# Cross attention scores of a whole sequence in four row tiles, masked keys, norms on ScalarE

### Which function is being tuned?

```python
x = x + _L0_attn_ref(_layernorm(x), ...)
x = x + _L0_xattn_ref(_layernorm(x), ctx_1024, ctx_1024, mask, w_q, w_k, w_v, w_o)   # "project"
x = x + _L0_ffn_ref(_layernorm(x), ...)
x = x + _L1_attn_ref(_layernorm(x), ...)
x = x + _L1_xattn_ref(ctx_1024, ctx_1024, _layernorm(x), mask, W_out, b_out)         # "plain"
x = x + _L1_ffn_ref(_layernorm(x), ...)

def _L0_xattn_ref(q, k, v, mask, w_q, w_k, w_v, w_o):
    Q, K, V = proj(q, w_q), proj(k, w_k), proj(v, w_v)        # B, 16 heads, S, 16
    scores = jnp.einsum('bqhd,bkhd->bhqk', Q, K) / math.sqrt(D_K)
    scores = jnp.where(mask == 0, jnp.float32(-1000000000.0), scores)
    x = jnp.einsum('bhqk,bhkd->bqhd', jax.nn.softmax(scores, axis=-1), V)
    return x.transpose(0, 2, 1, 3).reshape(B, S, D) @ w_o.T

def _layernorm(x, axis=-1, eps=1e-05):
    return (x - mean(x)) / jnp.sqrt(var(x) + eps)
```

### What does the change do?

- Scores are made for a whole sequence in one step, S0 and S1 in place of S0 to S3. There are four row tiles of 32 rows, one bank for each, and the stationary operand is the queries, unmasked. The moving operand is the keys in two copies side by side, each with the rows of one of the two heads of a tile set to zero, 256 columns.
- The queries are copied once, not four times; the keys are copied twice, not once.
- The scores have one set of four banks in place of two sets of two: S of one sequence waits for the last X of the sequence ahead of it.
- The norms (LN2, and LN4 in "project") go from VectorE to ScalarE, as scale times input plus shift. The shift is the negated mean, made on VectorE, times the reciprocal deviation, multiplied on GpSimd.
- Both lists of steps have a new order.

```diff
@@ TensorE
-                    if name in ("S0", "S1", "S2", "S3"):
-                        g = int(name[1])
-                        b = g // 2
-                        if g == 0:
+                    if name in ("S0", "S1"):
+                        b = int(name[1])
+                        if b == 0:
                             wait(pe, s_q, U.nth())
                             wait(pe, s_k, U.nth())
-                        wait(pe, s_less, U.nth(4 * GH, GH * (g - 1) - 1))
-                        for kk in range(4):
-                            for j in range(2):
-                                rows, cols = slice(64 * j, 64 * j + 64), slice(P * b, P * b + P)
-                                mm = nc.tensor.matmul(s_ps[g % 2][j][:, P * kk:P * kk + P], qT[u][rows, kk, g % 2, cols], kT[u][rows, g % 2, cols],
-                                                      start=True, stop=True)
+                        wait(pe, s_less, U.nth(4 * GH, 2 * GH * b - 1))
+                        for c in range(DC):
+                            for i in range(P // TILE):
+                                rows = slice(TILE * i, TILE * i + TILE)
+                                mm = nc.tensor.matmul(s_ps[i][:, PER * P * c:PER * P * c + PER * P], qT[u][rows, c, P * b:P * b + P],
+                                                      kT[u][rows, c, b, :, :].rearrange("p e k -> p (e k)"), start=True, stop=True)
                         mm.then_inc(s_scores, 1)
@@ ScalarE
-                        for mk in range(4):
-                            ins = nc.scalar.activation(flat(qT[u][:, mk, :, :]), m_ps[bank_of(src, U)][:, :], ACT.Copy, scale=qmask[:, mk:mk + 1])
-                        ins.then_inc(s_q, 1)
+                        nc.scalar.activation(flat(qT[u]), m_ps[bank_of(src, U)][:, :], ACT.Copy).then_inc(s_q, 1)
...
-                        nc.scalar.activation(flat(kT[u]), m_ps[bank_of(src, U)][:, :], ACT.Copy).then_inc(s_k, 1)
+                        for e in range(PER):
+                            ins = nc.scalar.activation(kT[u][:, :, :, e, :], m_ps[bank_of(src, U)][:, :].rearrange("p (c b k) -> p c b k", c=DC, b=2),
+                                                       ACT.Copy, scale=kmask[:, e:e + 1])
+                        ins.then_inc(s_k, 1)
+                    elif name == "LN2":
+                        wait(act, s_rstd, U.nth())
+                        wait(act, s_full["LNT"], U.nth(ago=1))
+                        for b in range(2):
+                            ins = nc.scalar.activation(xn[:, b, :], xs[u][:, b, :], ACT.Identity, scale=rstd[:, b:b + 1], bias=shift[:, b:b + 1])
+                        ins.then_inc(s_ln, 1)
@@ GpSimd
-                        nc.gpsimd.tensor_tensor(rstd[:, :], var[:, :], power[:, :], ALU.pow).then_inc(s_rstd, 1)
+                        nc.gpsimd.tensor_tensor(rstd[:, :], var[:, :], power[:, :], ALU.pow).then_inc(s_raised, 1)
+                        pool.wait_ge(s_raised, U.nth())
+                        nc.gpsimd.tensor_tensor(shift[:, :], negm[:, :], rstd[:, :], ALU.mult).then_inc(s_rstd, 1)
@@ VectorE
-                        if h == 0:
+                        if h == 0 and g % 2 == 0:
                             if g == 0:
                                 wait(dve, s_mkd, U.nth())
-                            hold(s_scores, U.nth(4, g))
+                            hold(s_scores, U.nth(2, g // 2))
...
+                        nc.vector.tensor_scalar(negm[:, :], mv[:, :, 0], -1.0, None, ALU.mult)
                         nc.vector.tensor_scalar_add(var[:, :], mv[:, :, 1], EPS).then_inc(s_var, 1)
...
-                    elif name == "LN2":
-                        wait(dve, s_rstd, U.nth())
-                        wait(dve, s_full["LNT"], U.nth(ago=1))
-                        for b in range(2):
-                            ins = nc.vector.tensor_scalar(xn[:, b, :], xs[u][:, b, :], mv[:, b, 0:1], rstd[:, b:b + 1],
-                                                          ALU.subtract, ALU.mult)
-                        ins.then_inc(s_ln, 1)
@@ the order in "plain" (that in "project" is new as well)
-        "E00-1 S2-1 B01-1 C13-2 OH0-2 X02-1 V2-2 ST0-3 OL0-2 QE X12-1 V3-2 MK T00-1 WO0-2 E10-1 C00-1 E01-1 CT B11-1 "
-        "T10-1 OR1-2 VE-1 B02-1 KE C10-1 LDR0-2 S3-1 B12-1 E11-1 T01-1 C01-1 X03-1 LDM+1 LDR1-2 E02-1 RS+1 X13-1 LDX+2 "
-        "LN2+1 S0 T11-1 C11-1 E12-1 ST1-3 V0-1 B03-1 XB0-2 X00 T02-1 S1 C02-1 T12-1 OH1-2 B13-1 X10 XO0-2 E03-1 C12-1 "
-        "OL1-2 V1-1 T03-1 X01 OR0-1 WO1-2 X11 E13-1 C03-1 B00 LNT+1 T13-1 LN1+2 XB1-2 B10 LDC+1 XO1-2"),
+        "B00-1 LN2 X10-1 E03-2 C12-2 WO1-3 B10-1 E13-2 LN1+1 T03-2 C03-2 X01-1 LNT T13-2 OH0-2 E00-1 OL0-2 C13-2 QE "
+        "XO1-3 X11-1 LDR0-2 V2-2 T00-1 XB0-2 V3-2 E10-1 C00-1 T10-1 B01-1 B11-1 S1-1 E01-1 C10-1 VE-1 OR1-2 X02-1 "
+        "LDX+2 T01-1 WO0-2 E11-1 RS+1 C01-1 X12-1 CT OH1-2 KE ST1-3 T11-1 C11-1 MK B02-1 V0-1 X03-1 XO0-2 X13-1 E02-1 "
+        "LDM+2 B12-1 V1-1 T02-1 E12-1 S0 OL1-2 LDC+1 OR0-1 B03-1 B13-1 LDR1-2 X00 ST0-2 C02-1 XB1-2 T12-1"),
```

More of the change, by code:

```diff
@@ L230, with cross_phase @@
     "project": (
[5 rows of a table removed]
[5 rows of a table added]
     "plain": (
[4 rows of a table removed]
[4 rows of a table added]
 }
-def cross_phase(nc, tag, kind, x_in, x_out, ctx_in, mask_in, ident, w, qmask, follow=None):
+def cross_phase(nc, tag, kind, x_in, x_out, ctx_in, mask_in, ident, w, kmask, follow=None):
     project = kind == "project"
@@ L305, in cross_phase @@
         power = sb("power", [P, 2])
-        qT = [sb(f"qT{u}", [P, 4, DC, 2 * P]) for u in range(2)]
-        kT = [sb(f"kT{u}", [P, DC, 2 * P]) for u in range(2)]
+        negm = sb("negm", [P, 2])
+        shift = sb("shift", [P, 2])
+        qT = [sb(f"qT{u}", [P, DC, 2 * P]) for u in range(2)]
+        kT = [sb(f"kT{u}", [P, DC, 2, PER, P]) for u in range(2)]
         cs = [sb(f"cs{u}", [P, 2, D]) for u in range(2)]
@@ L321, in cross_phase @@
         oT = [sb(f"oT_{part}", [P, OC, P]) for part in ("high", "low")]
-        s_ps = [[pb(f"s{g}{j}") for j in range(2)] for g in range(2)]
+        s_ps = [pb(f"s{i}") for i in range(P // TILE)]
         t_ps = pb("t")
@@ L341, in cross_phase @@
         s_xh, s_xl, s_ch, s_cl = sem("norm_highs_made"), sem("norm_lows_made"), sem("ctx_highs_made"), sem("ctx_lows_made")
-        s_q, s_k, s_v = sem("queries_masked"), sem("keys_copied"), sem("values_spread")
+        s_q, s_k, s_v = sem("queries_copied"), sem("keys_masked"), sem("values_spread")
         s_var, s_rstd, s_ln, s_mkd = sem("variances_made"), sem("rstd_made"), sem("norms_made"), sem("masks_converted")
@@ L349, in cross_phase @@
             stats3, mv3, var3, rstd3 = sb("stats3", [P, 2, 6]), sb("mv3", [P, 2, 2]), sb("var3", [P, 2]), sb("rstd3", [P, 2])
+            negm3, shift3, s_pow3 = sb("negm3", [P, 2]), sb("shift3", [P, 2]), sem("sum_powers_made")
             s_var3, s_rstd3, s_ln3, s_st3 = sem("sum_variances_made"), sem("sum_rstd_made"), sem("sum_norms_made"), sem("sum_norms_stored")
             s_t3, s_cx, s_lg, s_lb, s_stat3 = sem("sums_transposed"), sem("sums_copied"), sem("logits_made"), sem("logits_biased"), sem("sum_statistics_chain")
-        s_zero, s_one, s_pow = sem("value_zeros_set"), sem("ones_set"), sem("power_set")
+        s_zero, s_one, s_pow, s_raised = sem("value_zeros_set"), sem("ones_set"), sem("power_set"), sem("powers_made")
         s_stat, s_sinv, s_fence = sem("statistics_chain"), sem("sums_inverted"), sem("fence")
@@ L431, in emit @@
                         wait(pool, s_ln3, U.nth(ago=1))
-                        nc.gpsimd.tensor_tensor(rstd3[:, :], var3[:, :], power[:, :], ALU.pow).then_inc(s_rstd3, 1)
+                        nc.gpsimd.tensor_tensor(rstd3[:, :], var3[:, :], power[:, :], ALU.pow).then_inc(s_pow3, 1)
+                        pool.wait_ge(s_pow3, U.nth())
+                        nc.gpsimd.tensor_tensor(shift3[:, :], negm3[:, :], rstd3[:, :], ALU.mult).then_inc(s_rstd3, 1)
                     elif name in ("OL0", "OL1"):
@@ L601, in emit @@
                         wait(act, s_full[src], U.nth())
-                        nc.scalar.activation(flat(kT[u]), m_ps[bank_of(src, U)][:, :], ACT.Copy).then_inc(s_k, 1)
+                        for e in range(PER):
[8 more added lines that the diff above has]
+                        ins.then_inc(s_ln, 1)
+                    elif name == "LN4":
+                        wait(act, s_rstd3, U.nth())
+                        wait(act, s_t3, U.nth(ago=1))
+                        wait(act, s_st3, U.nth(ago=1) * 16)
+                        for b in range(2):
+                            ins = nc.scalar.activation(xn3[:, b, :], xout[b][:, :], ACT.Identity, scale=rstd3[:, b:b + 1], bias=shift3[:, b:b + 1])
+                        ins.then_inc(s_ln3, 1)
                     elif name == "VE" and project:
@@ L619, in emit @@
                         h, g = int(name[1]), int(name[2])
-                        if h == 0:
```

(27 more changed lines are left out.)

### What did one profiled run look like?

One profiled execution on the slowest core, in us unless ns is written; L12 is line 12 of the kernel. 1 busy time (PEld: TensorE's weight loads), 2 busy tenths in 40 slices (PEclk: granted clock), 3 DMA queues, 4 the chain that ended last, 5 costly groups with the idle time before them and its releaser, 6 DMA issues. The chain is left out here.

```text
span 4483.2 us, 113574 instructions
## 1 busy us (share of the span) xinstructions
PE 4207.0 (94%) x39303; PEld 3750.5 (84%) x39304; DVE 3053.5 (68%) x11449; ACT 2292.1 (51%) x5619; POOL 1393.5 (31%) x1494
## 2 busy tenths in 40 slices
PE   8999999999799999837999797999989999999999
PEld 7999999999688888726999696888778888888887
DVE  5555555555388888765554576999867777777776
ACT  4666555666466666502554454888743333333332
POOL 1222222222255555401443234888730000000000
PEclk9999999999899999856999898999989999999999
DMA  3000000000122222102442222222220000000000
GB/s 86 23 21 22 24 25 21 21 21 19 46 67 64 76 65 73 50 0 61 108 86 52 72 75 62 80 79 78 64 83 10 20 10 17 14 15 16 10 15 10
DMA packets 190436, 197.78 MB, mean 44 GB/s; under 512 B 18321, under 2 KB 180513, under 8 KB 189985
## 3 DMA queue, kind: packets, MB, share of 16 engines
q1 hardware_dynamic: 173024, 160.84, 11.9%
q0 software_dynamic: 17152, 33.57, 3.3%
HBM read 135.62 MB, written 58.72 MB: 43 GB/s over the span
## 5 line engine op out<-in xcount | busy, mean ns | idle before, releaser
L423 POOL TENSOR_TENSOR xattn_prob<-xattn_prob,xattn_nmax 128x512 f32<-128x512 f32 x512 | 533.5, 1053 | 338.2 <-DVE xattn_nmax L625 334.7
L625 DVE CUSTOM_DVE_ANT_0 xattn_prob<-xattn_s,xattn_maskadd 128x128 f32<-128x128 f32 x2048 | 454.7, 284 | 48.9 <-PE xattn_s L486 41.6
L2269 ACT ACTIVATE moe_hT<-moe_h 128x512 fp32r<-128x512 f32 x272 | 171.8, 632 | 521.8 <-DVE moe_h L2360 521.8
L586 ACT ACTIVATE xattn_probT<-xattn_t 128x512 f32<-128x512 f32 x512 | 305.7, 597 | 243.7 <-PE xattn_t L506 240.1
L1008 ACT ACTIVATE attn_prob<-attn_prob,attn_nmax 128x128 f32<-128x128 f32 x1024 | 397.1, 397 | 27.4 <-DVE attn_nmax L1084 27.4
L2375 DVE SCALAR_TENSOR_TENSOR moe_acc<-moe_d,moe_comb,moe_acc 128x256 f32<-128x256 f32 x960 | 396.8, 476 | 0.0
L880 POOL TENSOR_TENSOR attn_prob<-attn_prob,attn_rinv 128x512 f32<-128x512 f32 x256 | 259.7, 1040 | 417.8 <-DVE attn_rinv L1090 417.8
L506 PE MATMUL xattn_t<-ident,xattn_prob 128*128 128x128 f32 x2048 | 328.3, 283 | 5.0 <-ACT xattn_probT L586 4.6
L572 ACT ACTIVATE xattn_prob<-xattn_prob 128x512 f32<-128x512 f32 x512 | 322.0, 629 | 9.3 <-POOL xattn_prob L423 9.3
L2229 PE MATMUL moe_d<-moe_wdown_high,moe_hT 128*128 128x256 f32 x1088 | 314.0, 289 | 9.4 <-DVE moe_acc L2375 8.2
L2362 DVE TENSOR_TENSOR moe_hT_lo<-moe_h,moe_hT 128x512 fp32r<-128x512 f32 x272 | 188.4, 693 | 189.8 <-ACT moe_hT L2269 189.8
(11 more groups left out here) (354 smaller groups left out, 13025.1 us busy)
## 6 DMA issues: line engine op xcount, KB each, us to landing
xattn_cs<-ctx SPq DMA_DIRECT2D x64, 256.0 KB, 3.4
x_after_xattn<-xattn_xout SPq DMA_DIRECT2D x128, 128.0 KB, 2.1
expert_w_full<-L_ffn_W SPq DMA_DIRECT2D x16, 1024.0 KB, 6.6
attn_xs<-x SPq DMA_DIRECT2D x32, 256.0 KB, 2.7
attn_xres<-x SPq DMA_DIRECT2D x64, 128.0 KB, 2.1
x_after_attn<-attn_xout SPq DMA_DIRECT2D x64, 128.0 KB, 1.7
xattn_xs<-x_after_attn SPq DMA_DIRECT2D x32, 256.0 KB, 2.7
xattn_maskraw<-mask_Bx1xSxS_ik SPq DMA_DIRECT2D x64, 128.0 KB, 2.2
```

Of the source, the lines that this page charges most:

```text
L423: nc.gpsimd.tensor_tensor(prob[g][:, hs, :], prob[g][:, hs, :], nmax[g][:, hs].unsqueeze(2).to_broadcast([P, 4, P]), ALU.subtract).then_in ...
L586: nc.scalar.activation(probT[g % 2][h][:, :, :].rearrange("p h q -> p (h q)"), t_ps[:, :], ACT.Copy).then_inc(s_ptc, 1)
L625: nc.vector.tensor_tensor_reduce(out=prob[g][:, head, :], in0=s_ps[g % 2][head // 4][:, P * (head % 4):P * (head % 4) + P], in1=maskadd[u] ...
```

### What were the times without the change?

| what | value |
|---|---|
| median of 3 runs | 4483.92 us (4481.99 to 4485.91) |
| the profiled execution: its time, its span | 4484.88 us, 4483.2 us |
| mean granted clock of TensorE in it | 0.96 of full |
| busy over the span: TensorE, VectorE, ScalarE, GpSimd | 94%, 68%, 51%, 31% |
| scores on TensorE, both stages | 4096 passes, first start 1217.8 us, last 3228.8 us |
| GpSimd, small power of 128x2 (RS), 2800 to 3200 us | mean 0.70 us |

### Did it help?

Run time went down by 2.2%.

| | median | runs |
|---|---|---|
| before | 4482.95 us | 4481.38 to 4485.91, 4 runs |
| after | 4383.28 us | 4382.25 to 4386.92, 4 runs |
| ratio | 0.9776 | 95% interval 0.9764 to 0.9788 |

The kernel became 99.7 us, 2.2%, faster. The profiled executions have spans of 4483.2 and 4381.3 us, at the same mean granted clock of TensorE, 0.96.

A forecast was written before the change was run, and what follows sets the result against it. TensorE was taken to bound the stage with projections, TensorE and VectorE together the plain one. From 4484 us, 70 and 26 us were taken off, giving 4388 us, range 4350 to 4430, with chance 0.90 of faster.

The forecast's parts named there:

- TensorE bounds the stage with projections, and its gain comes through there: 70 us: Cross attention with projections: TensorE, busy 384.68 of 405 us, is the bound; 2.4 us a unit makes 77, counted as 70.
- The whole gain of that stage is TensorE's, and VectorE, rid of both norms, has slack: Stage with projections: the gain is TensorE's 2.4 us a unit; VectorE, busy 341.73 of 405 us, loses both norms.
- The new score step costs 0.9 to 1.0 us: Scores on TensorE: 16 passes of 256 columns in four tiles, estimated at twice the value product's 0.46 us, twice a unit.
- The plain stage gains 26 us, as TensorE falls to 12.5 us a unit, VectorE to 13.5 and the unit to 14.1: Plain cross attention, bound by TensorE and VectorE together: the unit falls from 14.9 us by 0.8, 26 us in all.
- GpSimd rises to 12.9 us a unit: Plain stage, GpSimd: its new product raises its work from 12.2 to 12.9 us a unit.
- A reciprocal and a product cover the refill of the single set of banks: Scores no longer double-buffered: a reciprocal and product of outputs between last read and next scores cover the refill.
- The way to end slower, row tiles that don't overlap,: Score passes in 32-row tiles run alone, about 0.21 us each, 6.8 us a unit, some 4610 us; slower had chance 0.06.

### Why was the prediction right in its sum, and where it was wrong?

The forecast was 4388 us, the measured time is 4383.28 us. A unit below is two sequences; each of the two cross attentions, the one with projections ("project") and the one without ("plain"), has 32 of them.

The main cause of the 99.7 us is that the scores hold TensorE half as long: one step of 16 passes took 1.09 us before and takes 1.08 us now with twice the columns in twice the row tiles, and a unit has two such steps in place of four, 2.2 us for 4.4. With these steps alone made twice over, everything else as in the new kernel, 1.7 us a unit came back and the time went to 4476.34 us, 93.1 us up. In "project", where TensorE was busy all of 400 us, this is a matter of TensorE's load: 46.5 us of the 79.0 that this stage had gained. In "plain" the same run cost 45.3 us where the change had gained only 16.8. TensorE was busy there for 378.18 of 400 us and VectorE waited 22.7 us for scores, so part of the 45.3 may be the longer refill of the single set of banks.

The shorter scores pay only together with the other two parts. With the norms alone put back on VectorE the new kernel lost 82.1 us, with the old order of steps it lost 216 us. Here the reasons that the forecast gave were too simple:

- *TensorE bounds the stage with projections, and its gain comes through there: 70 us.* It came, 79.0 us (672.1 to 593.1 us). TensorE was busy for 395.87 of 400 us before and 398.70 after, while the unit fell from 20.8 to 18.2 us.
- *The whole gain of that stage is TensorE's, and VectorE, rid of both norms, has slack.* The slack is there, 16.2 us of work in a unit of 18.2. But the forecast took TensorE's gain as independent of the norms, and this step failed. With only the norms put back on VectorE the new kernel took 4465.36 us, and this stage 48.2 us more: VectorE was then busy for 381.06 of 400 us, TensorE for 373.19. How near VectorE was before the change was hidden by the stretch that was read, 1500 to 1905 us, which ran past the stage's steady part: 341.73 of 405 us. In 1400 to 1800 us VectorE was busy for 353.62, which is 18.4 us of a unit of 20.8. A unit of 18.2 us can't hold that.
- *The new score step costs 0.9 to 1.0 us.* It is 1.08 us, so TensorE gained 2.2 us a unit and not 2.4. The 70 us were passed all the same, since the stage gained 79.0 / 32 = 2.5 us a unit. The score steps made twice over cost it only 1.45 us a unit, so about 1.0 of the 2.5 us goes with the new order and the norms, as far as such a difference can be split.
- *The plain stage gains 26 us, as TensorE falls to 12.5 us a unit, VectorE to 13.5 and the unit to 14.1.* It gained 16.8 us. TensorE fell to 13.2 us (366.10 us over 27.75 units), VectorE to 13.8 (382.52 us), and the unit to 14.4. The mechanism was right: this stage is now VectorE's, TensorE is down at 366 of 400 us, and with the norms put back it took 30.9 us more.
- *GpSimd rises to 12.9 us a unit.* It stands at 345.46 / 27.75 = 12.4 us: the product of 128x2 takes 0.20 us, where the power of the same shape, taken for its price, takes 0.70.
- *A reciprocal and a product cover the refill of the single set of banks.* That holds in the new order: VectorE waited for scores for 11.8 of 400 us in "project" and for none in "plain". In the old order, with all else as in the new kernel, it waited for 58.2 and 32.8 us, in "plain" TensorE's loads for the scores waited 52.4 us for the banks besides, and the kernel took 4599.25 us. In that order the change ends 2.5% slower.
- *The way to end slower, row tiles that don't overlap,* didn't come about: 16 passes of 256 columns in 1.08 us are 0.068 us a pass. Its price doesn't add up either: 2.4 us more in 64 units is 154 us, so 4638 us and not 4610. The ways that were there, and weren't named, lay in the order: the new scores alone in the old order took 4612.68 us, the norms alone 4523.99 us, and the old scores in the new order 4565.73 us.

The errors of the two stages, +9 and -9 us, nearly cancelled. That is luck, and the sum is better than its terms. Of the rest, 4.7 us lie between the stages, in code that was not changed. From the last sum of "project" to the loading of the plain stage's bias, 3.5 of them, it was 848.5 us before and 845.0 after, and 845.9 to 847.8 in the six experiments, whatever part of the change they held; what made these few us is not shown.

The Trainium skill's "TensorEngine Tiling (Array Packing)", section "Performance Considerations", says: "Tiling speeds up TensorE but not PSUM evacuation". The kernel with the norms on VectorE agrees: there VectorE, at 381 of 400 us the fullest engine, ended the unit at 19.9 us, and about half of its work, 144.0 and 50.9 us, was reading the scores out of PSUM.

What stays open: how fast the old scores would be with a list as well fitted as the two that were measured. The hand-made lists show that the parts don't work in each other's order, not what each part is worth at its best. No run tried the fewer copies of queries by themselves either. ScalarE made four of 0.69 us a unit before, and in both kernels that had them beside ScalarE's norms TensorE waited for them, 20.5 and 24.0 of 400 us, so they may have a share in what those two kernels lost.

### What carries over to other kernels?

Where two engines are about a tenth apart, price the second as if the first were already faster. Here, in the new order, the kernel with the norms moved but 1.7 us a unit of score passes put back on TensorE was 9 us faster than the kernel before. The one with the new scores but the norms, 3.2 us a unit, still on VectorE was 20 us faster, and the one with both reliefs 100 us. Read busy shares from a stretch that lies wholly in the steady part, and divide by units. A change that gives up a second set of banks, or moves a step to another engine, needs a new order of steps, and may be slower than nothing when tried in the old one, as both were here (4599.25 and 4523.99 us against 4485).

### What did the runs show of the hardware?

- A tensor_scalar of 128x256 on VectorE took from 0.40 to 1.27 us in one and the same kernel, 0.84 us in the mean, in the stage with projections. The kernel with the norms put back, the norm of `xs` in 1400 to 1800 us (shortest, median and longest in ns), and a stretch of its timeline:

```profile
L689 DVE TENSOR_SCALAR xattn_xn<-xattn_xs,xattn_rstd,xattn_shift x40: 400/836/1274, 1404.0 to 1784.4; 128x256 f32<-128x256 f32 x40
```
```profile
1603.60 1.59 DVE L689 TENSOR_SCALAR xattn_xn<-xattn_xs,xattn_rstd,xattn_shift 128x256 f32<-128x256 f32 x2
1603.68 1.04 POOL L428 TENSOR_TENSOR xattn_prob<-xattn_prob,xattn_nmax 128x512 f32<-128x512 f32 x1
```

  These two took 1.59 us together, while a subtraction of 1.04 us ran on GpSimd. Near the stage's start two such norms stood between two instructions of GpSimd, with none beside them, and took 0.73 us:

```profile
1208.02 0.20 POOL L435 TENSOR_TENSOR xattn_shift<-xattn_negm,xattn_rstd 128x2 f32<-128x2 f32 x1
1210.26 0.73 DVE L689 TENSOR_SCALAR xattn_xn<-xattn_xs,xattn_rstd,xattn_shift 128x256 f32<-128x256 f32 x2
1211.14 0.70 POOL L433 TENSOR_TENSOR xattn_rstd<-xattn_var,xattn_power 128x2 f32<-128x2 f32 x1 [2.92 <-DVE xattn_xn L689]
```

  The rest of the trace agrees. Of the 80 norms on VectorE in 1400 to 1800 us, the 20 beside which GpSimd ran nothing took 0.40 us each, the 60 that overlapped an instruction of GpSimd took 0.51 to 1.27 us, 1.13 in the median. On ScalarE the same norm took 0.587 to 0.592 us in all 56 cases of the plain stretch. The Trainium skill's "SBUF — State Buffer", section "Who interferes with whom", names `tensor_scalar` among the operations that can enter a two-port mode and so contend for the pair of ports shared with GpSimd, and says that the other then "fully blocks". The durations with and without GpSimd beside them agree with that. It makes such an operation a good one to move to ScalarE, beyond its bare time.
- In four row tiles of 32 rows, 16 passes of 256 columns held TensorE for 1.08 us, 0.068 us a pass. By their starts in the trace of the kernel after, the passes of four tiles began 0.007 us apart, and the next four followed 0.20 us later (0.30 us for the first change of passes in a step): the tiles do run side by side. In the kernel with the scores made twice, 32 such passes held TensorE for 1.94 us. The second 16 cost 0.86 us where the first cost 1.08, so doubling a step doesn't double its time.
